# A routed gated FFN behind attention: one route of 71 tiles a matrix, routed in two parts

## What was changed

Each matrix has one route of 71 tiles, 213 in all. A route is made in two parts of 2048 tokens. The first part fixes the places of its rows: the tiles that its rows fill (the first 25 are sure to be such) come first, then the tiles that both parts share, then those of the second part alone. The first 25 gate tiles may run when the first part is routed, while the last macros are normalised; the second part of the gate route and both parts of the up route are computed by VectorE between the copies of gate tiles 2 to 35. The inner tiles of the first half run in up tiles 42 to 64, at two for three tiles, those of the second half in down tiles 1 to 16, at one for each. All down products are scattered to their tokens' slots by GpSimd's indirect DMA; before, those of the first half were stored sorted and gathered back. The output of the first half is combined beside down tiles 46 to 61. All tiles are written out one by one where there were loops.

```diff
-GATE = Route(0, "gate", 0, 0, T, 0)
-UP = [Route(1 + h, "up", 1, h * H, H, (T + h * H) // B) for h in range(2)]
-DOWN = [Route(3 + h, "down", 2, h * H, H, (2 * T + h * H) // B) for h in range(2)]
+HT = T // 2
+NT = 2 * T + E - 1
+FIRST = 2 * HT + E - 1
+SURE = 2 * HT - E + 1
+GATE, UP, DOWN = ROUTES = [Route(n, m) for n, m in enumerate(("gate", "up", "down"))]
...
+GATE_A, GATE_B, UP_A, UP_B, DOWN_A, DOWN_B = ROUTINGS
+INNER_UP = {42 + 3 * t // 2: t for t in range(HT)}
+INNER_DOWN = {1 + t: HT + t for t in range(HT)}
+OUT_AT = {46 + t: t for t in range(HT)}
+WHOLE_UP, WHOLE_DOWN = range(65, NT), range(18, 26)
...
 # GpSimd
+            for s in range(NT):
+                if s + AHEAD < NT:
+                    gather_rows(UP.base + s + AHEAD)
+                if s == FIRST + 1:
+                    products_stored(UP.base + FIRST - 1)
+                    for t in range(2):
+                        gather_products(t)
+                if s in INNER_UP and INNER_UP[s] + 2 < HT:
+                    gather_products(INNER_UP[s] + 2)
...
+            for s in range(NT):
+                if s + AHEAD == SURE:
+                    pool.wait_ge(routed.sem, DOWN_B.n + 1)
+                    inter_stored(T)
+                if s + AHEAD < NT:
+                    gather_rows(DOWN.base + s + AHEAD)
+                if s >= 1:
+                    scatter_rows(s - 1)
+                if s in INNER_DOWN and INNER_DOWN[s] + 2 < T:
+                    gather_products(INNER_DOWN[s] + 2)
+            scatter_rows(NT - 1)
...
 # VectorE
+            occupancy(GATE_A)
+            mixed_out(M - 2, 0, M // 2 - 1)
+            take_logits(M - 4, 6)
+            take_ranks(GATE_A, 7, 0)
+            normalise(M - 3)
+            projected(M - 2)
+            top_of_macro(M - 4)
+            places(GATE_A)
+            mixed_out(M - 1, 1, M // 2 - 1)
+            take_logits(M - 3, 6)
+            normalise(M - 2)
+            one_hots(GATE_A, 0)
+            one_hots(GATE_A, 1)
+            projected(M - 1)
+            one_hots(GATE_A, 2)
+            one_hots(GATE_A, 3)
+            experts(GATE_A)
+            close_table(GATE_A, 3, 0)
+            top_of_macro(M - 3)
+            take_logits(M - 2, 6)
+            top_of_macro(M - 2)
+            normalise(M - 1)
...
+            for s in range(NT):
+                copied(GATE.base + s)
+                if s == 2:
+                    take_logits(M - 1, 1)
+                    top_of_macro(M - 1)
+                    occupancy(GATE_B)
+                if s == 4:
+                    take_ranks(GATE_B, 3, 0)
+                if s == 5:
+                    places(GATE_B)
+                if s in range(7, 7 + BATCHES):
+                    one_hots(GATE_B, s - 7)
...
+                if s == 16:
+                    take_ranks(UP_A, 3, 0)
+                    occupancy(UP_B)
+                    places(UP_A)
...
+                if s == 25:
+                    places(UP_B)
```

More of the change, by code:

```diff
@@ L50 @@
 OFF_GROUP = -1.0e30
-class Route:
[L56 to L73, removed]
@@ new lines, with halved, halves @@
+ROUTINGS = [Routing(n) for n in range(2 * len(ROUTES))]
+GATE_A, GATE_B, UP_A, UP_B, DOWN_A, DOWN_B = ROUTINGS
+CHUNKS = 4
+OUT_SLOTS = 4
+INNER_UP = {42 + 3 * t // 2: t for t in range(HT)}
+INNER_DOWN = {1 + t: HT + t for t in range(HT)}
+OUT_AT = {46 + t: t for t in range(HT)}
+WHOLE_UP, WHOLE_DOWN = range(65, NT), range(18, 26)
+def halved(g):
+    r, slot = ROUTES[g // NT], g % NT
+    return slot not in (WHOLE_DOWN if r is DOWN else WHOLE_UP if r is UP else ())
+def halves(g):
+    first = DOWN.base if g >= DOWN.base else 0
+    return sum(halved(k) for k in range(first, g + 1))
@@ L95, with sent @@
+def sent(g, slots, first=0):
+    return 16 * ((g - first) // slots + 1)
 class Steps:
@@ L154, in block_kernel @@
         x2_d = dram("x2_d", [TOK, D])
[L155 to L159, removed]
+        inter_d = dram("inter_d", [TOK, INNER])
+        sorted_d = {r: dram(f"sorted{r.n}", [NT * P, INNER]) for r in (GATE, UP)}
+        y_d = dram("y_d", [1 + 2 * TOK + NT * P, D])
         bank = [ctx.enter_context(nc.psum_tensor(f"bank{i}", [P, 512], F32)) for i in range(8)]
@@ L272, in block_kernel @@
                for b in range(2)]
+        assert used[0] >= still_used_to
+        inter_in = cut(3 * INNER)
+        inter_t, *inter = [inter_in[:, b * INNER:(b + 1) * INNER] for b in range(3)]
         class OneHots:
             def __init__(self, area):
-                rows, tiles = B * P, 2 * B * GATE.nt
+                rows, tiles = B * P, 2 * B * (NT - SURE)
                 self.row = [area[:, b * rows:(b + 1) * rows].bitcast(BF16).rearrange("p (t q) -> p t q", t=2 * B)
@@ L282, in __init__ @@
                              for b in range(2)]
[L283 to L293, removed]
+                self.ends = area[0:1, 2 * (rows + tiles):2 * (rows + tiles) + 3 * E * (NT - SURE)]
+        before_inner, in_ring, in_in8 = OneHots(inter_in), OneHots(ring[:, 0:3 * INNER]), OneHots(in8)
+        one_hots_of = {k: before_inner if k.n < 4 else in_ring if k is DOWN_A else in_in8 for k in ROUTINGS}
+        out_in = [in8[:, c * 2 * INNER:(c + 1) * 2 * INNER].rearrange("p (t k d) -> p t k d", k=2, d=D)
+                  for c in range(CHUNKS)]
         dve_step, pool_step = sig("vector_step"), sig("pool_step")
@@ L348, in block_kernel @@
         c_u = sig("c_u")
[L349 to L355, removed]
+        c_t_mm, c_t_ready, c_log_mm, c_lg = sig("c_t_mm"), sig("c_t_ready"), sig("c_log_mm"), sig("c_lg")
@@ L357, in give @@
+        c_stored = [sig(f"c_stored{b}") for b in range(2)]
+        o_y0, o_sum, o_ready = sig("o_y0"), sig("o_sum"), sig("o_ready")
+        out_stored = sig("out_stored")
         def give(eng, *signals):
@@ L468, in _ @@
-            with sp.Fori(0, H // 4) as it:
-                for b in range(4):
-                    t = it * 4 + b
-                    sp.wait_ge(o_ready.sem, o_ready.after(t))
-                    sp.dma_start(out[ds(t * P, P), :], out_s[b]).then_inc(o_stored[b].sem, 16)
-            for b in range(LAST_SLOTS):
-                sp.wait_ge(phase[DOWN[1]].y_stored[b].sem, phase[DOWN[1]].out(DOWN[1], b))
-            tiles = H // CHUNKS
-            for c in range(CHUNKS):
-                rows = y_d[1 + c * 2 * P * tiles:1 + (c + 1) * 2 * P * tiles, :]
-                sp.dma_start(last_in[c].rearrange("p t k d -> p t (k d)"),
-                             rows.rearrange("(t p k) d -> p t (k d)", p=P, k=2)).then_inc(chunk_loaded[c].sem, 16)
@@ new lines, in _, with take_products @@
+            for t in range(HT):
+                store_inter(t)
+            sp.wait_ge(routed.sem, UP_B.n + 1)
+            load_as_freed(2, w_down, UP)
+            for t in range(HT, T):
+                store_inter(t)
+            tiles = HT // CHUNKS
+            out_v = out.rearrange("(t p) d -> p t d", p=P)
+            def take_products(part):
+                for c in range(CHUNKS):
+                    t = part * HT + c * tiles
+                    rows = y_d[1 + t * 2 * P:1 + (t + tiles) * 2 * P, :]
+                    sp.dma_start(out_in[c].rearrange("p t k d -> p t (k d)"),
+                                 rows.rearrange("(t p k) d -> p t (k d)", p=P, k=2)).then_inc(chunk_loaded[c].sem, 16)
@@ new lines, in put_out @@
+            def put_out(part):
+                for c in range(CHUNKS):
+                    t = part * HT + c * tiles
+                    sp.wait_ge(o_ready.sem, part * CHUNKS + c + 1)
+                    sp.dma_start(out_v[:, t:t + tiles, :], out_in[c][:, :, 0, :]).then_inc(out_stored.sem, 16)
+            for part, last in enumerate((FIRST - 1, NT - 1)):
+                for b in range(OUT_SLOTS):
+                    s = last - (last - b) % OUT_SLOTS
+                    sp.wait_ge(y_scattered[b].sem, sent(s, OUT_SLOTS))
+                if part == 1:
+                    sp.wait_ge(out_stored.sem, 16 * CHUNKS)
+                take_products(part)
+                put_out(part)
@@ new lines, in scatter_rows, with products_stored, inter_stored @@
+            def scatter_rows(s):
+                g = DOWN.base + s
+                pool.wait_ge(y_ready.sem, g + 1)
+                pool.indirect_dma_start(y_d[:, :], indexed(slots[:, s:s + 1]), y_down[s % OUT_SLOTS], None)\
+                    .then_inc(y_scattered[s % OUT_SLOTS].sem, 16)
+            def products_stored(g):
+                for b in range(2):
+                    pool.wait_ge(y_stored[b].sem, sent(g - (g - b) % 2, 2))
+            def inter_stored(t):
+                for b in range(2):
+                    pool.wait_ge(c_stored[b].sem, 16 * (t // 2))
@@ new lines, in _ @@
+            pool.wait_ge(x2_stored.sem, x2_stored.landed(HT // SUB - 1))
+            pool.wait_ge(routed.sem, GATE_A.n + 1)
+            for s in range(SURE):
+                gather_rows(GATE.base + s)
+            pool.wait_ge(x2_stored.sem, x2_stored.landed(M - 1))
```

(232 more changed lines are left out.)

1077 lines of the change are left out of this document (430 added, 647 removed).

## The program it belongs to

```python
def moe_linear(x, router_w, expert_w):            # top 2 of 8 experts
    vals, idx = top_k(x @ router_w.T, 2)
    combine = sum over the two of softmax(vals) * one_hot(idx)
    return sum(combine[:, e:e+1] * (x @ expert_w[e].T) for e in range(8))

x = x + attention(layernorm(x))                   # 4096 x 256
h = layernorm(x)
g = moe_linear(h, router_gate, w_gate)            # 256 -> 1024
u = moe_linear(h, router_up, w_up)                # 256 -> 1024
inter = silu(g) * u
return x + moe_linear(inter, router_down, w_down) # 1024 -> 256
```

## Where the time went without the edit

| what | value |
|---|---|
| time, median of 3 runs | 1463.64 us (1462.56 to 1465.59) |
| the profiled execution, its own time | 1463.11 us |
| its span in the profile | 1461.3 us |
| TensorE busy | 1321.3 us (90%) |
| VectorE / ScalarE / GpSimd busy | 602.5 / 480.2 / 465.4 us |
| moved by DMA | 315.27 MB, mean 216 GB/s |
| chain of waits that ended last: TensorE, VectorE, DMA, "issue" | 82%, 6%, 4%, 4% |
| 330 to 390 us (gate route): TensorE busy | 22.4 of 60 us, granted clock 0.50 to 0.52 |
| 1025 to 1060 us (up to down): TensorE busy | 22.5 of 35 us, granted clock 0.71 and 0.83 |
| 1430 to 1462 us (end): TensorE busy | 6.7 of 32 us |

### Its profile

One profiled execution on the slowest core, in us unless ns is written; L12 is line 12 of the kernel. 1 busy time (PEld: TensorE's weight loads), 2 busy tenths in 40 slices (PEclk: granted clock), 3 DMA queues, 4 the chain that ended last, 5 costly groups with the idle time before them and its releaser, 6 DMA issues.

```text
span 1461.3 us, 21526 instructions
## 1 busy us (share of the span) xinstructions
PE 1321.3 (90%) x5638; PEld 861.1 (59%) x5639; DVE 602.5 (41%) x1515; ACT 480.2 (33%) x809; POOL 465.4 (32%) x473
## 2 busy tenths in 40 slices
PE   4999999993699999999999599999699999899993
PEld 2554568882344444444444355554589899788882
DVE  6445346777732321111111255555245445322223
ACT  1333311110022222222222356554355555222222
POOL 2000012230222222222221455550445452266651
PEclk9999999995599999999999799999799999999997
DMA  6222344416256457665555799997999995366655
GB/s 204 87 109 92 144 173 174 175 45 213 70 205 235 173 178 237 208 206 186 179 179 177 257 344 366 360 367 256 394 354 339 326 348 201 109 196 201 202 171 187
DMA packets 99029, 315.27 MB, mean 216 GB/s; under 512 B 14624, under 2 KB 32800, under 8 KB 91808
## 3 DMA queue, kind: packets, MB, share of 16 engines
q0 software_dynamic: 40224, 136.87, 27.1%
q10 hardware_dynamic: 32992, 88.91, 17.1%
q1 hardware_dynamic: 25760, 88.83, 16.9%
HBM read 184.26 MB, written 130.29 MB: 215 GB/s over the span
## 4 chain that ended last, share of the span: by engine, by line
PE 82%; DVE 6%; DMA 4%; issue 4%; ACT 3%; POOL 1%; ACTq 1%; DVEq 0%; POOLq 0%; SPq 0%
PE bank L1081 49%; PE bank L1057 7%; PE bank L978 4%; PE bank L1124 4%; PE bank L912 4%; PE bank L906 3%; PE bank L1117 2%; PE bank L967 2%; PE bank L964 2%; PE bank L934 2%; PE bank L993 1%; PE bank L900 1%; DVE arena L1643 1%; DMA sorted<-arena 1%; PE bank L887 1%
## 5 line engine op out<-in xcount | busy, mean ns | idle before, releaser
L1081 PE MATMUL bank<-arena 128*128 x2440 | 832.4, 487 | 4.7 <-ACT arena L753 2.6
L1081 PEld LDWEIGHTS bank<-arena 128*128 128x128 f32 x2440 | 447.1, 192 | 246.8 <-issue 219.0
L575 POOL DMA_INDIRECT arena<-x_d,ids x149 | 143.1, 961 | 386.9 <-PE bank L1057 309.8
L1587 DVE COPY arena<-bank 128x512 f32<-128x512 f32 x142 | 98.0, 690 | 354.5 <-PE bank L1081 337.6
L753 ACT ACTIVATE arena<-bank 128x256 f32<-128x256 f32 (+1 forms) x227 | 103.7, 457 | 285.8 <-PE bank L1057 136.9
L764 ACT ACTIVATE arena<-bank 128x512 f32<-128x512 f32 (+1 forms) x188 | 103.3, 550 | 252.5 <-PE bank L1081 234.7
L1057 PEld LDWEIGHTS bank<-ident,arena 128*128 128x128 f32 x922 | 116.8, 147 | 90.4 <-issue 81.2
L1057 PE MATMUL bank<-ident,arena 128*128 128x128 f32 x922 | 143.2, 280 | 21.0 <-issue 15.4
L583 POOL DMA_INDIRECT arena<-sorted,pos_gate x64 | 60.1, 939 | 144.8 <-DVE arena L1643 116.3
L575 POOL DMA_INDIRECT arena<-inter_d,ids x78 | 76.1, 976 | 90.2 <-DVE slots L1580 26.6
L1659 DVE COPY arena<-bank 128x512 f32<-128x512 f32 x71 | 48.9, 689 | 133.8 <-PE bank L1057 130.4
(11 more groups left out here) (199 smaller groups left out, 1222.2 us busy)
## 6 DMA issues: line engine op xcount, KB each, us to landing
sorted<-arena ACTq DMA_DIRECT2D x149, 512.0 KB, 3.0
inter_d<-arena SPq DMA_DIRECT2D x32, 512.0 KB, 4.1
gate_d<-arena SPq DMA_DIRECT2D x8, 1024.0 KB, 3.9
v_d<-arena SPq DMA_DIRECT2D x8, 1024.0 KB, 3.9
arena<-gate_d SPq DMA_DIRECT2D x8, 1024.0 KB, 5.1
arena<-v_d SPq DMA_DIRECT2D x8, 1024.0 KB, 6.8
arena<-in_w_gate SPq DMA_DIRECT2D x8, 1024.0 KB, 4.8
arena<-in_w_up SPq DMA_DIRECT2D x8, 1024.0 KB, 5.7
```

The costliest lines, as they stand in the source:

```text
L575: pool.indirect_dma_start(dst, None, source[:, :], indexed(ids[r][:, i:i + 1]))\
L1081: ins = pe.matmul(bank[4 + 2 * (j % 2) + h][:, 0:w], rows_t[j % 2][:, k * P:(k + 1) * P], w_sb[:, ds(e * SLAB + (k * width + h * w), w)], ...
L1587: dve.tensor_copy(y_s[j % 2][:, 512:1024], bank[5 + 2 * (j % 2)][:, :]).then_inc(n.half_ready.sem, 1)
```

## Forecast, written ahead of the run

TensorE was taken to bound the kernel from the first gate tile on. Terms: 1464 - 26 - 30 - 38 - 12 - 10 + 12 + 8 = 1368 us, range 1340 to 1405.

## Timing with the edit

Change in run time: -5.0%.

The changed kernel takes 1391.3 us (median of 4 runs, 1388.04 to 1396.59), the kernel before beside it 1464.62 us: ratio 0.9504, 95% interval 0.9472 to 0.9537. That is 73 us less where 96 were forecast; the time lies inside the range, 23 us above the predicted one. The profiled execution is the longest of the four, 1396.59 us with a span of 1394.8 us.

A forecast was written before the change was run, and what follows sets the result against it.

The forecast's parts named there:

- Tiles removed: Whole kernel, 227 tiles become 213: seven up tiles fewer save 26 us, seven down tiles fewer save 30 us.
- The earlier first gate product: Start of the gate route: half the routing is ready when projections end, near 335 us; 38 us of about 55 counted.
- Inner tiles packed: Inner tiles in 24 up and 16 down slots: packed stretches ask for some 390 GB/s, charged 12 us.
- The seam between the up routes: Between the two up routes, where TensorE worked 3.84 us in 15 at clock 0.54: it vanishes, saving 12 us.
- The seam between the down routes: Between the two down routes: this wait goes too, priced at 10 us by likeness to the up seam.
- Routing between the gate tiles: Gate tiles: long placements on VectorE between the product copies hold TensorE, charged 8 us.
- The way to slower: Gate tiles: routing stalls lower TensorE's clock for 35 tiles; with doubled DMA cost and first wait unwon, about 1515 us; slower 0.04.

## Looking back

### Why the prediction was right in sign and range, and 23 us short

The main cause of the gain is TensorE work that is gone and a wait of TensorE that is gone. Fourteen fewer tiles are worth 25.6 + 30.3 = 56 us by their periods of 3.65 us (up) and 4.33 us (down). No run took tiles away alone, but with five empty tiles added to each of the three routes the kernel took 57.9 us longer, 58.2 being 15 tiles at those periods. The early start of the gate tiles is worth 30 us: with the whole gate route made first, and all else as changed, the kernel took 1421.0 us for 1391.3. The two make 86 us. The inner tiles, which gather the gate and up products of 128 tokens and make the down layer's input of them, are packed closer and give 24 us back, nearly all in the down stage; the seams between routes that are gone add about 8 us. That makes 70 us, and 73 were measured.

Point by point, forecast against measured (us):

```
                                                       forecast   measured
7 up tiles and 7 down tiles fewer                         -56       -55.9
first gate product earlier                                -38       -39.7
seam between the two up routes gone                       -12        -4.6
seam between the two down routes gone                     -10        -3.3
inner tiles packed closer                                 +12       +24.2 (down 22.8, up 1.4)
routing between the gate tiles                             +8       +14.6
gate to up, and the rest                                    0        -1.8
sum (measured: spans of the profiled executions)          -96       -66.5
```

The first row is tiles times their period, so it is no measurement of its own. The profiled execution of the changed kernel was the longest of four, 5 us above the median; part of the two largest misses is that execution. The 16 down tiles beside inner tiles took 147.8 us in it and 145.6 and 146.0 us in two kernels that leave them as they are, and the intervals of gate tiles 7 and 8 took 6.44 and 5.85 us in it and 5.7 and 4.2 us in five others.

- **Tiles removed: right.** The forecast priced them by the period of the same work, and five tiles more a route cost that period.
- **The earlier first gate product: right, in part by luck.** That it would move was read from the trace. How far was not: the forecast counted 38 of some 55 us, and no row gave the 17 us that it held back for routing steps on VectorE. The first gate product came at 350.7 us for 390.4.
- **Inner tiles packed: the term was mis-sized.** The forecast charged 12 us for the up and the down stage together because 347 GB/s moved before and some 390 would be asked for. The up stage lost only 1.4 us. The down stage, with an inner tile beside every tile where it was one in two, lost 22.8 us: a slot, one down tile with its inner tile, moves 3.28 MB, and at the 382 GB/s that the stretch of 980 to 1120 us reached this takes 8.6 us where TensorE needs 6.94 us. That could be worked out before: the bytes of a slot over the 401 to 415 GB/s of the kernel before's fullest stretches (1025 to 1060 us) give 7.9 to 8.2 us. With the gathers of gate and up products halved in bytes and as many as before, which leaves half of each row out, the 16 tiles beside inner tiles took 132.7 us instead of 147.8 and the kernel 1376.3 us. Most of them stopped at 7.5 to 8.1 us, as GpSimd's six issues take 7.98 us a tile; with the scatters of these tiles replaced by a plain store from ScalarE's queue as well, 123.7 us and 1370.9 us. Moving the gathers ahead of the scatter in GpSimd's queue alone gave 1387.4 us, the plain store alone 1386.9 us, 4 us less each, which the noise nearly covers. So transport is the main cause, with 15 us. GpSimd's issue time, which the forecast did not have at all, is a smaller one and less surely shown: the plain store on top of fewer bytes gained 5.5 us, which the noise nearly covers, and of the 9.0 us by which the 16 tiles became shorter 5.9 lie in a single interval that held an inner tile's store behind a load of down weights. What the traces do not part is the rate from the landing time: fewer bytes also landed sooner, and no run had a third buffer for inner tiles.
- **The seam between the up routes: the step failed.** The row of 815 to 830 us, where TensorE worked 3.84 us in 15 at a clock of 0.54, was priced at 12 us and read as the change of routes. It is mostly the wait for the first inner tile, which needs the last product of the first half stored, gathered and worked through. The kernel before (chain of waits; L583 the product gathers):

```profile
802.57 5.00 DMA sorted<-arena
...
810.24 0.95 POOL arena L583
...
813.98 5.94 DMA arena<-sorted,pos_up
```

  and the kernel after, where no route ends at this place (L630 the product gathers):

```profile
775.45 2.61 DMA sorted<-arena
...
778.83 0.94 POOL arena L630
...
782.57 8.54 DMA arena<-sorted,pos_up
```

  The same chain of store, gathers and landing stands in both. The interval of this tile was 22.14 us and is 18.05 us (its excess is counted with the packed tiles above). What went with the seam itself is 4.6 us. That this wait was the inner tile's is read from the two chains; no run moved the first inner tile.
- **The seam between the down routes: mis-sized.** The forecast gave it 10 us by its likeness to the up seam, that is, by the wrong wait; 3.3 us were gained. The seven intervals up to the second down route took 11.4 us over the period, and the five in which the second part is now routed 8.1 us.
- **Routing between the gate tiles: mis-sized, 14.6 for 8 us.** Most gate intervals, from one product's start to the next, are 3.65 us. Those of tiles 0 to 2 take 4.53 to 5.39 us (first product at a low clock, the last macro's transposes and logits, which were ahead of the route before), tiles 7 and 8 6.44 and 5.85 us, 18 and 19 6.23 and 5.45 us, 27 5.31 us: each time behind a long run of placements on VectorE. Tile 7 waited longer for a store of 7.70 us ahead of it, where the median of such stores is 3.0 us; it ran while the gate weights were loaded.
- **The way to slower did not come.** The forecast's strongest one was that routing between the gate tiles stalls TensorE until its clock falls for 35 tiles. The stalls in the gate tiles stay at 3 us or less each, and TensorE's clock is 0.91 to 1.00 in every 20 us from 360 to 500 us.

### What to carry to other kernels

Where two stages are packed closer, divide the bytes of a slot by the highest rate that the trace shows, and count the issues of the engine that gathers, issue gap and all; TensorE's time is only one of three floors, and here the other two, 8.6 and 8.0 us, lay above its 6.94 us. A stretch in which the leading engine stands is no price for what ends nearby until the chain says which wait it is: remove the seam, and the wait for the first dependent transfer stays. Tiles of a flat pipeline can be priced at their period: 15 more cost 57.9 us where the periods give 58.2.

### What the runs showed of the hardware

Most indirect DMAs cost GpSimd as much whatever they moved: 0.94 us with 0.30 us behind it for a gather of 128 KB and for one of 512 KB, and 0.95 to 0.97 us for a gather of half rows; a few took up to 1.97 us. Halving the bytes relieved the DMA queues, from 382 to 281 GB/s over 1000 to 1100 us, and not GpSimd.

The rate reached 398 GB/s over 100 us with the plain store, and single slices of 3.5 us moved 426 GB/s. The Trainium skill's page "DMA: Bandwidth & Descriptors" (Bandwidth) has 425 GB/s for a 16 MB transfer issued from GpSimd, and the fullest slices here agree. The same section names about 358 GB/s of HBM as what binds a transfer between HBM and SBUF, and as what each core gets when both cores of an HBM domain stream. This kernel runs on one core, and its measured 398 GB/s stands above that figure; no run here shows two cores.
